# A graph network with residual LayerNorm: the last graph's scaling moves from ScalarE to VectorE for two tiles, and SyncE issues its last store

**Profiler page.** How to read it: one execution, slowest core, us unless ns; L and a number is a source line. 1 busy time by engine, 2 the same in 40 slices (tenths; PEclk the granted TensorE clock), 3 DMA queues, 4 the chain that set the end, 5 groups by cost and what they waited for, 6 DMA issues and landing times.

```text
span 421.6 us, 6963 instructions
## 1 busy us (share of the span) xinstructions
PE 411.5 (98%) x2533; PEld 370.0 (88%) x2533; DVE 307.8 (73%) x646; ACT 180.6 (43%) x306; POOL 103.1 (24%) x79
## 2 busy tenths in 40 slices
PE   7999999999999999999999999999999999999993
PEld 5789989898898989989898898989989898998993
DVE  3745877959688695977959687795977869687544
ACT  3626263352625516163352625426163451625245
POOL 3042212323022232212323122232302323124012
PEclk9999999999999999999999999999999999999999
DMA  7793053170714517062260804417062361101003
GB/s 217 229 174 56 1 142 58 56 143 25 153 21 118 81 50 149 9 143 47 77 122 25 169 5 124 75 50 149 25 139 37 103 99 43 56 2 50 2 2 101
DMA packets 135806, 35.06 MB, mean 83 GB/s; under 512 B 117104, under 2 KB 134768, under 8 KB 135792
## 3 DMA queue, kind: packets, MB, share of 16 engines
q1 hardware_dynamic: 135648, 34.74, 36.9%
q10 hardware_dynamic: 144, 0.13, 0.1%
HBM read 26.48 MB, written 8.39 MB: 83 GB/s over the span
## 4 chain that ended last, share of the span: by engine, by line
PE 92%; DMA 2%; DVE 2%; SPq 1%; issue 1%; POOL 1%; ACT 0%; POOLq 0%; DVEq 0%
PE acc_b L310 10%; PE acc_b L312 10%; PE acc_b L311 10%; PE acc_c L310 10%; PE acc_c L312 10%; PE acc_c L311 10%; PE acc_a L312 5%; PE acc_a L311 5%; PE acc_a L310 5%; PE acc_a L348 5%; PE acc_a L349 5%; PE acc_a L352 5%; DMA adj_raw<-in_adj 2%; POOL x_lo L253 1%; DVE stats L675 0%
## 5 line engine op out<-in xcount | busy, mean ns | idle before, releaser
L253 POOL TENSOR_TENSOR x_lo<-x_rows,x_hi 128x1024 fp32r<-128x1024 f32 x15 | 36.2, 2412 | 160.8 <-DVE x_hi L635 150.4
L310 PE MATMUL acc_c<-s_hi,adjT_hi 128*128 128x256 f32 x248 | 70.3, 283 | 0.1
L311 PE MATMUL acc_c<-s_lo,adjT_hi 128*128 128x256 f32 x248 | 70.2, 283 | 0.0
L312 PE MATMUL acc_c<-s_hi,adjT_lo 128*128 128x256 f32 x248 | 70.2, 283 | 0.0
L496 ACT ACTIVATE axT_hi<-acc_a 128x512 fp32r<-128x512 f32 x32 | 19.1, 598 | 107.0 <-PE acc_a L312 105.8
L489 ACT ACTIVATE adjT_hi<-turned 128x512 fp32r<-128x512 f32 x62 | 36.7, 599 | 56.1 <-DVE turned L591 50.2
L268 POOL TENSOR_TENSOR rstd<-var_eps,minus_half 128x2 f32<-128x2 f32 x30 | 22.4, 748 | 141.6 <-DVE var_eps L663 141.6
L689 DVE TENSOR_SCALAR y<-y,mean,rstd 128x256 f32<-128x256 f32 x56 | 50.6, 945 | 4.6 <-POOL rstd L268 4.6
L310 PE MATMUL acc_b<-adjT_hi,s_hi 128*128 128x512 f32 x128 | 49.8, 389 | 0.0
L311 PE MATMUL acc_b<-adjT_lo,s_hi 128*128 128x512 f32 x128 | 49.8, 389 | 0.0
L312 PE MATMUL acc_b<-adjT_hi,s_lo 128*128 128x512 f32 x128 | 49.8, 389 | 0.0
(11 more groups left out here) (89 smaller groups left out, 980.9 us busy)
## 6 DMA issues: line engine op xcount, KB each, us to landing
adj_raw<-in_adj SPq DMA_DIRECT2D x60, 256.0 KB, 4.5
out_y<-y SPq DMA_DIRECT2D x31, 256.0 KB, 2.2
x_rows<-in_x SPq DMA_DIRECT2D x15, 512.0 KB, 3.6
adj_raw<-in_adj SPq DMA_DIRECT2D x1, 1024.0 KB, 7.5
w_raw<-in_W SPq DMA_DIRECT2D x3, 256.0 KB, 4.9
x_rows<-in_x SPq DMA_DIRECT2D x4, 128.0 KB, 4.2
b_rows<-in_b SPq DMA_DIRECT2D x1, 512.0 KB, 12.7
out_y<-y SPq DMA_DIRECT2D x1, 128.0 KB, 1.8
```

What stands on the lines that cost most here:

```text
L253: nc.gpsimd.tensor_tensor(x_lo[:], x_rows[s][:], x_hi[:].bitcast(F32), ALU.subtract).then_inc(x_lo_ready, 1)
L310: nc.tensor.matmul(acc, st_hi, mv_hi, start=start, stop=False)
L311: nc.tensor.matmul(acc, st_hi, mv_lo, start=False, stop=False)
L312: return nc.tensor.matmul(acc, st_lo, mv_hi, start=False, stop=stop)
```

**Starting point.**

| | us |
|---|---|
| median of three runs | 423.73 (423.12 to 423.89) |
| the profiled execution's own time | 423.4 |
| its span | 421.6 |
| PE busy | 411.5 (98%) |
| DVE busy | 307.8 (73%) |
| ACT busy | 180.6 (43%) |
| POOL busy | 103.1 (24%) |

**Task.**

```python
def _gcn_layer(x, adj, W, b):
    support = jnp.einsum('bnf,fh->bnh', x, W)
    return jnp.einsum('bnm,bmh->bnh', adj, support) + b
h = relu(_gcn_layer(x, adj, W1, b1))
h = relu(_gcn_layer(h, adj, W2, b2))
y = x + _gcn_layer(h, adj, W3, b3)
out = (y - mean(y)) / sqrt(var(y) + 1e-5)     # over the 256 features
```

**Modification.** VectorE scales tiles 0, 1 and 3 of the last graph after it has made all four variances; ScalarE scales tile 2 alone and issues its store; SyncE issues the stores of tiles 0 and 1 (together) and of tile 3, the last. GpSimd negates one mean instead of three. ScalarE no longer waits for the mean of the graph before the last, nor for the root of tile 2, as the wait that stays comes after both.

```diff
--- before.py
+++ after.py
@@ -239,8 +239,16 @@
 
             store_scaled(B - 2, 1, range(2))
             store_scaled(B - 2, 2, range(2, 4))
-            store_scaled(B - 1, 4, range(2))
-            store_scaled(B - 1, 5, range(2, 3))
+
+            def store_last(tiles):
+                mine = slice(tiles.start, tiles.stop)
+                sp.dma_start(out_dram[B - 1, :, mine], y[(B - 1) % SLOTS][:, mine]
+                             ).then_inc(stored[(B - 1) % SLOTS], DMA)
+
+            sp.wait_ge(y_normed, 2 * (B - 2) + 2)
+            store_last(range(2))
+            sp.wait_ge(y_normed, 2 * (B - 2) + 3)
+            store_last(range(3, 4))
             sp.wait_ge(stored[(B - 2) % SLOTS], 2 * dma_count(0, B - 2))
             sp.wait_ge(stored[(B - 1) % SLOTS], 2 * dma_count(0, B - 1 - SLOTS) + 3 * DMA)
 
@@ -296,10 +304,10 @@
             bias_x(0, B - 2)
             bias_x(0, B - 1)
             root(0, B - 2, HALF_PARTS)
-            for part in LAST_PARTS[:-1]:
-                n = part[1][0]
-                root(0, B - 1, [part], last_var, last_rstd)
-                nc.gpsimd.tensor_scalar(minus_mean[:, n:n + 1], mean_var[:, n, 0:1], -1.0, None, ALU.mult
+            root(0, B - 1, LAST_PARTS[:-1], last_var, last_rstd)
+            for _, tiles, _ in LAST_PARTS[2:-1]:
+                mine = slice(tiles.start, tiles.stop)
+                nc.gpsimd.tensor_scalar(minus_mean[:, mine], mean_var[:, mine, 0], -1.0, None, ALU.mult
                                         ).then_inc(minus_ready, 1)
             root(0, B - 1, LAST_PARTS[-1:], last_var, last_rstd)
 
@@ -566,20 +574,17 @@
                 return nc.scalar.activation(y_n, y_n, ACT.Copy, scale=root[:, n:n + 1])
 
             for i, tiles, _ in HALF_PARTS:
-                act.wait_ge(mean_ready, 2 * (B - 2) + i + 1)
                 act.wait_ge(rstd_ready, 2 * (B - 2) + i + 1)
                 for n in tiles:
                     last = centre_and_scale(B - 2, n, mean, rstd, n + 1)
                 last.then_inc(y_scaled, 1)
-            for i, tiles, _ in LAST_PARTS[:-1]:
-                act.wait_ge(rstd_ready, 2 * (B - 1) + i + 1)
-                act.wait_ge(minus_ready, i + 1)
-                centre_and_scale(B - 1, tiles[0], minus_mean, last_rstd, MT + i + 1).then_inc(y_scaled, 1)
-            i, tiles, _ = LAST_PARTS[-1]
-            mine = slice(tiles.start, tiles.stop)
-            act.wait_ge(y_normed, 2 * (B - 2) + 1)
-            act.dma_start(out_dram[B - 1, :, mine], y[(B - 1) % SLOTS][:, mine]
-                          ).then_inc(stored[(B - 1) % SLOTS], DMA)
+            for i, tiles, _ in LAST_PARTS[2:-1]:
+                act.wait_ge(minus_ready, 1)
+                centre_and_scale(B - 1, tiles[0], minus_mean, last_rstd, MT + 1).then_inc(y_scaled, 1)
+                mine = slice(tiles.start, tiles.stop)
+                act.wait_ge(y_scaled, 3)
+                act.dma_start(out_dram[B - 1, :, mine], y[(B - 1) % SLOTS][:, mine]
+                              ).then_inc(stored[(B - 1) % SLOTS], DMA)
 
         @block.vector
         def _(dve):
@@ -751,7 +756,7 @@
             s3(B - 1)
             dve.wait_ge(x_biased, B)
             add_last(LAST_PARTS)
-            scale(0, B - 1, LAST_PARTS[-1:], mean_var[:, :, 0], last_rstd)
+            scale(0, B - 1, LAST_PARTS[:2] + LAST_PARTS[3:], mean_var[:, :, 0], last_rstd)
 
 
 def kernel(x, adj, L0_gnn_W1, L0_gnn_b1, L0_gnn_W2, L0_gnn_b2, L0_gnn_W3, L0_gnn_b3):
```

**Forecast.** The prediction took ScalarE's drain, last at 421.2 us and 3.0 us after its issue, to set the end; issuing 0.35 us earlier gave 423.73 - 0.35 = about 423.4 us, range 422.5 to 424.1.

**Effect.** New time over old: 0.9984, so close to no change.

| | before | after |
|---|---|---|
| median | 423.45 us (422.74 to 424.46, 22 runs) | 422.90 us (422.27 to 423.69, 22 runs) |
| ratio to before | | 0.9984 (0.9978 to 0.9991) |
| span of the profiled execution | 421.6 us | 420.7 us |
| its own time | 423.4 us | 422.46 us |
| ScalarE's instructions in the built program | 201 | 192 |

The ratio stands for 0.0016 x 423.45 = 0.7 us; the two medians differ by 0.55 us and the two profiled spans by 0.9 us.

What follows compares the result with a forecast made beforehand.

Steps and rivals of the forecast that it cites:

- the gap that was to move by 0.35 us: ScalarE's 3.0 us between last issue and drain; if on its own queue, issuing 0.35 us earlier moves the end 0.35 us earlier.
- side case: At the program's end: ScalarE's shorter program ends without the gap, SyncE's drain sets the end, about 0.9 us go: 422.8; no separate chance.
- main case: At the program's end: ScalarE's drain, at about 420.85, stays last behind its earlier issue, giving about 423.4 us.
- the dropped waits were put at nothing: ScalarE's dropped waits, with three fewer negated means, were said to stand on nothing that ends last; no gain counted.
- the case that the gap hangs on the stores in flight: Strongest opposing case, at the program's end: bunched bytes and later last store cost 0.2 to 0.9 us, 423.9 likelier; no separate chance.
- VectorE has room for two more scales: Before the last scale: VectorE idles 0.76 us before 417.36, and a pair of such scales takes 0.74.
- the last scale starts at 417.45: VectorE's last scale was forecast to start near 417.4 to 417.5 instead of 417.36, 0.05 to 0.15 us later.
- SyncE's drain comes at 420.4: At the program's end: SyncE's drain was forecast at 420.1 to 420.5 instead of 419.9, still before ScalarE's at about 420.85.

**Why the prediction was right in its size and wrong in its main step.**

The prediction was 423.4 us, a gain of 0.35 us, with 422.5 to 424.1 as its range and 0.73 on a change within 0.2%. Measured were 422.90 us and a ratio of 0.9984 (0.9978 to 0.9991): in the range, the right way, and within 0.2%, with the far end of the interval just beyond. But the course that was thought likeliest isn't the one that happened, so that the class came out right partly by luck: the gap that was to move by 0.35 us vanished, and SyncE's drain, 0.4 us before the end that was forecast, kept the gain small.

- **The main cause of the gain: ScalarE's program became 9 instructions shorter (201 to 192), and the gap of 3.0 us before its end was gone.** Before, ScalarE came to the program's end 3.0 us after its last issue and last of all engines, at 421.2 us; after, right behind its issue, at 417.7. With the kernel after and 9 instructions put back in as waits long met (the padding), it came at 421.4 us and the kernel took 423.68 us, a ratio of 1.0000 (0.9991 to 1.0009): the gain was gone. With the kernel before and only 5 waits dropped that a later wait implies, it came at 418.2 and the kernel took 422.20 us, a ratio of 0.9969 (0.9957 to 0.9981). ScalarE's scales and stores were the same on both sides of each of these comparisons.
- **What speaks for code loading** is a transfer: in each of the three kernels with 201 ScalarE instructions an 8 KB packet of the instruction queue comes inside the gap, and none of those with 192, 195 and 196 has it. It came at 419.6 us in the kernel before, at 419.9 with the padding and at 418.1 in the kernel before with its last store moved to SyncE and the length kept, and ScalarE's drain followed 1.5 to 1.7 us later each time. The trace doesn't name the engine that a packet is for, so that it is ScalarE's is inferred from this coincidence. The Trainium skill, "Runtime: NRT & Kernel Launch", section "Instruction fetch mechanics", says that a taken branch whose target isn't in the two loaded pages forces a fetch before execution goes on. The trace with the last store on SyncE agrees: it records a branch of ScalarE at 417.2, the packet at 418.1 and the drain at 419.8. The same section gives refills in blocks of 16 KiB. Here each of the three kernels has two packets of 8 KB more than the others, 2.2 to 2.4 us apart, and the drain comes between them; whether the two are one block isn't shown.
- **The step that failed:** that the 3.0 us hang on ScalarE's own queue, so that the end moves with its issue, 0.35 us earlier. They hang on the length of its program, and were gone altogether at 192 instructions. Nor did they move with the issue where they stayed: with the padding the issue ended 0.4 us earlier than before (417.76 against 418.18), and ScalarE's drain came 0.2 us later (421.4 against 421.2). The prediction had a side case, a shorter program without the gap and SyncE's drain setting the end, a gain of 0.9 us. That is the mechanism that happened, and the 0.9 us by which the profiled spans differ; the ratio's gain is 0.7, and that the side case's 422.8 us lies so near the measured 422.90 owes something to the median before, which came out at 423.45 and not 423.73. It stood behind the main case since the rows told only that the gap was there, not what filled it; the packet at 419.6 us was a hint in the trace of before.
- **A second step that failed:** the dropped waits were put at nothing. True of the time they waited, since a later wait covers each, but not of their number: dropped alone they gave 1.3 us. (The two negated means fewer, which the prediction counts as three, are on GpSimd.)
- **A wrong sum:** for the case that the gap hangs on the stores in flight, the prediction puts the end 0.2 to 0.9 us later and names 424.3 us as the worst; 423.73 + 0.9 is 424.6.
- **Right:** VectorE has room for two more scales (0.73 us measured, 0.74 read), the last scale starts at 417.45 (0.05 to 0.15 us late was forecast, 0.09 measured), SyncE's drain comes at 420.4 (420.1 to 420.5 was forecast).
- **What the moves cost:** leaving scales and stores as they were and dropping the waits only, SyncE's drain stays at 419.9 and the span is 420.1; with the moves it is at 420.4 and the span 420.7. So the moves give back about 0.5 us of what the shorter program gains; the ratios, 0.9969 and 0.9984, say 0.6. The store of 256 KB leaves at 417.27 instead of 416.22 and crowds the last two: a store of 128 KB took 2.3 to 2.5 us to land instead of 1.8. Two causes are possible and not told apart. With the moves kept, but the last store issued by ScalarE again, nothing was won (0.9985, 0.9972 to 0.9998, with 2.5 us to land), which speaks for the crowding. With everything as before, but the last store issued by SyncE, it took 2.4 us, without any crowding that wasn't there before, which speaks for the issuing engine. An earlier start of the 256 KB store with the scales on VectorE wasn't run.

**What to carry to other kernels.**

Look at when each engine reaches the program's end, and not only at the last piece of work: an engine that stands microseconds behind its last instruction may be waiting for its own code, and then a few instructions less, even waits that cost nothing, can take the gap away. Judge such a change with its length held fixed (pad one side with waits that are met); otherwise a schedule gets the credit for a shorter program. And try to store early what is ready early: here the bytes held back until the last store went with a later end, though by what share was not isolated.

**What the runs showed of the hardware that was not expected.**

- The gap was 3.0 us before (418.18 to 421.2), 3.6 us with 9 instructions put back into the kernel after (417.76 to 421.4) and 2.6 us with no store on ScalarE (417.16 to 419.8). The part behind the instruction packet is nearly the same, 1.5 to 1.7 us; what differs is the part ahead of it, 1.4, 2.1 and 0.9 us. It is longest where 512 KB of stores were in flight, whose last bytes went at 419.8 with the packet at 419.9. That the code waits behind the stores is likely, but wasn't isolated.
- A ScalarE program 5, 6 or 9 instructions shorter takes the gap away, and 9 put back bring it again, though different instructions were taken out: none with 192, 195 and 196 instructions in this kernel, one with 201.
- A store of 128 KB took 2.4 us to land where SyncE issued it as the last, and 1.8 us where ScalarE did, with the stores ahead of it unchanged. It is one execution of each, and the cause is open.
- The root of one column took 0.68 us instead of 0.57 where VectorE scaled beside it.
